# A graph network: chunks of buckets before the sums of gathered tiles

### What does this kernel compute?

```python
# layer 0 (residual, over relu(layernorm(x)) = h0)
agg = segment_sum((h0 @ w_n)[src], dst)
x1  = x + relu(h0 @ w_s + agg)
h1  = relu(layernorm(x1))
# layer 1
att = sigmoid(h1[src] @ W_att[:d] + h1[dst] @ W_att[d:] + b_att)
agg = segment_sum((h1[src] @ W_msg + b_msg) * att, dst)
gi, gh = agg @ W_ih.T + b_ih, h1 @ W_hh.T + b_hh
r, z = sigmoid(gi_r + gh_r), sigmoid(gi_z + gh_z)
n = tanh(gi_n + r * gh_n)
out = x1 + batchnorm((1 - z) * n + z * h1)
```

### What was edited?

On TensorE the call of `sums` moves from the start of a part to its end: behind the chunk, and in layer 0 still ahead of `conv`. The overflow test, which stood at the start of part 116, now stands in part 123, at the first chunk of bucket group 6, and VectorE adds group 5 ahead of it. Group nodes start 8 parts later in layer 0. The general path gets one more wait.

```diff
-    SYNC = NG * SORT_EVERY + 4
+    SYNC_GROUP = min(g for g in range(NG) if CHUNK_AT[0][g * CPG[0]] >= NG * SORT_EVERY + 4)
+    SYNC_CHUNK = SYNC_GROUP * CPG[0]
+    SYNC = CHUNK_AT[0][SYNC_CHUNK]
...
-    NODES = [node_order(0, SYNC // 4 * 4), node_order(1, 0)]
+    NODES = [node_order(0, SYNC // 4 * 4 + 4), node_order(1, 0)]
...
         @block.vector
+            def check_buckets():
+                dve.wait_ge(dcol_ready, NG)
...
+                dve.wait_ge(flag_b, 5)
+                dve.wait_ge(acc_added[0], SYNC_GROUP)
+                bad_b = dve.value_load(bad_i[0:1, 1:2], min_val=0, max_val=1)
+                general(1, bad_b)
...
             for u in range(UEND[0]):
-                if u == SYNC:
-                    dve.wait_ge(dcol_ready, NG)
...
-                    general(1, bad_b)
...
                 for n in chunks_at(0, u):
-                    if n % CPG[0] == LAG[0] and n > CPG[0]:
+                    if n == SYNC_CHUNK:
+                        add_group(0, SYNC_GROUP - 1)
+                        check_buckets()
+                    elif n % CPG[0] == LAG[0] and n > CPG[0] and n != SYNC_CHUNK + LAG[0]:
                         add_group(0, n // CPG[0] - 1)
...
         @block.tensor
             for u in range(UEND[0]):
-                if u == SYNC:
-                    pe.wait_ge(flag_b, 5)
-                    bad_b = pe.value_load(bad_i[0:1, 1:2], min_val=0, max_val=1)
-                    general(1, bad_b)
                 if (m := at(0, u, 0)) is not None:
                     turn_h0(m)
-                if 0 <= u - 2 < VEND:
-                    sums(0, u - 2)
                 if (m := at(0, u, 3)) is not None:
                     project(m)
...
                     gather(0, n)
                     if n:
                         scatter(0, n - 1)
+                    if n == SYNC_CHUNK:
+                        pe.wait_ge(flag_b, 5)
+                        bad_b = pe.value_load(bad_i[0:1, 1:2], min_val=0, max_val=1)
+                        general(1, bad_b)
                     if n == NCHUNK[0] - 1:
                         scatter(0, n)
+                if 0 <= u - 2 < VEND:
+                    sums(0, u - 2)
                 if (m := at(0, u, 1)) is not None:
                     conv(m)
...
             for u in range(UEND[1]):
                 if (m := at(1, u, 0)) is not None:
                     gates(m)
-                if 0 <= u - 2 < VEND:
-                    sums(1, u - 2)
                 for n in chunks_at(1, u):
                     gather(1, n)
                     if n >= 2:
...
                         scatter(1, n - 1)
                         scatter(1, n)
+                if 0 <= u - 2 < VEND:
+                    sums(1, u - 2)
```

More of the change, by code:

```diff
@@ L707, in _ @@
             for u in range(UEND[0]):
-                if u == SYNC:
-                    act.wait_ge(flag_b, 5)
-                    bad_b = act.value_load(bad_i[0:1, 1:2], min_val=0, max_val=1)
-                    general(1, bad_b)
                 if (m := at(0, u, 2)) is not None:
@@ L719, in _ @@
                     keep_x(0, n)
+                    if n == SYNC_CHUNK:
+                        act.wait_ge(flag_b, 5)
+                        bad_b = act.value_load(bad_i[0:1, 1:2], min_val=0, max_val=1)
+                        general(1, bad_b)
                 if (m := at(0, u, 1)) is not None:
@@ L1213, in at @@
                 return NODE_AT[layer][u - back][0] if u - back in NODE_AT[layer] else None
+            def check_buckets():
+                dve.wait_ge(dcol_ready, NG)
+                v_.tensor_reduce(flags[:, 10:11], counts[:, 6], AX.X, ALU.max)
+                v_.tensor_reduce(flags[:, 11:12], counts[:, 7], AX.X, ALU.add).then_inc(flag_b, 1)
+                dve.wait_ge(flag_b, 1)
+                v_.tensor_scalar(flags[:, 12:13], flags[:, 10:11], float(P), None, ALU.is_gt)
+                v_.tensor_scalar(flags[:, 13:14], counts[:, 4, 0:1], flags[:, 11:12], float(E),
+                                 ALU.add, ALU.not_equal).then_inc(flag_b, 1)
+                dve.wait_ge(flag_b, 2)
+                v_.tensor_tensor(flags[:, 14:15], flags[:, 12:13], flags[:, 13:14], ALU.max).then_inc(flag_b, 1)
+                dve.wait_ge(flag_b, 3)
+                v_.tensor_tensor(flags[:, 15:16], flags[:, 14:15], flags[:, 5:6], ALU.is_gt)
+                v_.tensor_tensor(flags[:, 12:13], flags[:, 14:15], flags[:, 5:6], ALU.max).then_inc(flag_b, 1)
+                dve.wait_ge(flag_b, 4)
+                v_.tensor_copy(bad_i[:, 1:2], flags[0:1, 15:16])
+                v_.tensor_scalar(flags[:, 7:8], flags[:, 15:16], OFF, None, ALU.mult)
+                v_.tensor_copy(bad_i[:, 2:3], flags[0:1, 12:13]).then_inc(flag_b, 1)
+                dve.wait_ge(flag_b, 5)
+                dve.wait_ge(acc_added[0], SYNC_GROUP)
+                bad_b = dve.value_load(bad_i[0:1, 1:2], min_val=0, max_val=1)
+                general(1, bad_b)
             dve.wait_ge(agg_zeroed, 1)
@@ L1217, in _ @@
             general(0, bad)
-            made = 0
-            added = 0
             for u in range(UEND[0]):
-                if u == SYNC:
-                    dve.wait_ge(dcol_ready, NG)
[L1223 to L1241, removed]
-                    general(1, bad_b)
                 if (m := at(0, u, 2)) is not None:
@@ L1266, in _ @@
                 for n in chunks_at(0, u):
-                    if n % CPG[0] == LAG[0] and n > CPG[0]:
+                    if n == SYNC_CHUNK:
+                        add_group(0, SYNC_GROUP - 1)
+                        check_buckets()
+                    elif n % CPG[0] == LAG[0] and n > CPG[0] and n != SYNC_CHUNK + LAG[0]:
                         add_group(0, n // CPG[0] - 1)
-                        added += 1
                     if n == 0:
@@ L1387, in general @@
                                      ).then_inc(gen_mm[c // 2], 1)
+                    pe.wait_ge(gen_add[c // 2], gen_count(c) + (c == 2))
                     pe.nop()
```

### Where does the old version spend its time?

The page is one execution under the profiler, slowest core; times in us unless marked ns, Lnnn a source line. Parts: engine busy times, 40 slices in busy tenths (PEclk is TensorE's granted clock), DMA queues, the critical chain, the costliest instruction groups (busy, mean ns, idle before and its releaser), DMA issues. The chain is left out here.

```text
span 3920.0 us, 48070 instructions
## 1 busy us (share of the span) xinstructions
PE 2635.7 (67%) x16220; PEld 2424.7 (62%) x16220; DVE 2323.5 (59%) x5265; ACT 1074.9 (27%) x3071; POOL 2849.0 (73%) x2436
## 2 busy tenths in 40 slices
PE   1355655656777877777737777777777777777774
PEld 0355555645666767767726666666666666666664
DVE  8777777776655555554525555555556555555555
ACT  2000000000111111111104444444444444444444
POOL 4788777776577777777757777767777777777773
PEclk9777777877898989888957888888888888888887
DMA  6233333332477775665554332333323323333326
GB/s 159 63 62 55 58 54 48 56 52 53 55 84 88 84 91 83 82 80 81 77 94 104 71 71 66 67 67 69 67 63 72 70 64 67 67 66 71 67 57 165
DMA packets 304555, 290.84 MB, mean 74 GB/s; under 512 B 74187, under 2 KB 265736, under 8 KB 304074
## 3 DMA queue, kind: packets, MB, share of 16 engines
q0 software_dynamic: 77568, 160.16, 26.2%
q1 hardware_dynamic: 221252, 123.12, 15.4%
q10 hardware_dynamic: 5488, 4.45, 0.4%
HBM read 254.97 MB, written 34.23 MB: 74 GB/s over the span
## 5 line engine op out<-in xcount | busy, mean ns | idle before, releaser
L592 POOL DMA_INDIRECT rows<-h_table,srcT x1198 | 1435.6, 1198 | 490.5 <-issue 407.8
L597 POOL DMA_INDIRECT rows<-msg_table,srcT x1198 | 1373.9, 1147 | 485.2 <-issue 372.6
L1435 PE MATMUL ps<-selbuf,xbuf 128*128 128x256 f32 x2912 | 845.5, 437 | 430.3 <-DVE selbuf L1125 411.9
L1435 PEld LDWEIGHTS ps<-selbuf,xbuf 128*128 128x128 f32 x2912 | 596.8, 218 | 529.9 <-issue 447.7
L1401 PE MATMUL ps<-select,rows 128*128 128x128 f32 x4792 | 742.5, 308 | 269.3 <-DMA rows<-h_table,srcT 209.0
L1401 PEld LDWEIGHTS ps<-select,rows 128*128 128x128 f32 x4792 | 707.3, 222 | 311.5 <-DMA rows<-h_table,srcT 227.9
L1420 PE MATMUL ps<-table,obuf 128*128 128x128 f32 (+1 forms) x5824 | 815.1, 297 | 4.3 <-DVE obuf L1107 4.3
L1420 PEld LDWEIGHTS ps<-table,obuf 128*128 128x128 f32 x5824 | 780.8, 214 | 6.1 <-DVE obuf L1107 5.7
L687 ACT COPY xbuf<-ps 128x387 f32<-128x387 f32 (+2 forms) x434 | 225.2, 519 | 1918.5 <-PE ps L1420 1914.5
L1107 DVE TENSOR_TENSOR obuf<-slo_all,pcol 128x384 f32<-128x384 bf16 (+2 forms) x868 | 482.9, 597 | 13.3 <-PE ps L1420 13.1
L1088 DVE SCALAR_TENSOR_TENSOR select<-iota_c,dstW,select 128x128 f32<-128x128 f32 x1173 | 331.6, 345 | 234.1 <-ACT select L748 234.0
(11 more groups left out here) (206 smaller groups left out, 2024.0 us busy)
## 6 DMA issues: line engine op xcount, KB each, us to landing
slo_all<-slo_tab SPq DMA_DIRECT2D x182, 128.0 KB
slo_all<-slo_tab SPq DMA_DIRECT2D x238, 96.0 KB
rows<-h_table,srcT POOLq DMA_INDIRECT x1198
rows<-msg_table,srcT POOLq DMA_INDIRECT x1198
late<-ad_row SPq DMA_DIRECT2D x85, 128.0 KB, 3.3
msg_table<-msgb SPq DMA_DIRECT2D x98, 66.0 KB
table<-msg_table SPq DMA_DIRECT2D x14, 451.5 KB, 7.0
h_table<-table SPq DMA_DIRECT2D x7, 896.0 KB, 4.6
```

Of the source, the lines that this page charges most:

```text
L592: pool.indirect_dma_start(out=rows[:, s % 2, j, 0:D], out_offset=None, in_=h0_table, in_offset=bass.IndirectOffsetOnAxis(ap=srcT[:, s, j:j ...
L597: pool.indirect_dma_start(out=rows[:, s % 2, j, :], out_offset=None, in_=msg_table, in_offset=bass.IndirectOffsetOnAxis(ap=srcT[:, s, j:j ...
L1435: last = t.matmul(ps_acc, lhsT=x_of(layer, n)[:, i, 0:D], rhs=sel_of(layer, n)[:, i], start=(b == 0), stop=(b == NBK - 1))
```

### What were the times without the change?

| what | value |
|---|---|
| time, median of 3 | 3904.22 us |
| the profiled execution: its own time, its span | 3922.53 us, 3920.0 us |
| TensorE matmuls busy | 2635.7 us (67%) |
| VectorE busy | 2323.5 us (59%) |
| ScalarE busy | 1074.9 us (27%) |
| GpSimd busy (nearly all indirect DMAs) | 2849.0 us (73%) |
| TensorE before the scatter, waiting for VectorE's weighed selection | 411.9 us, 124 waits |
| TensorE before the sums, waiting for rows from the gathers of layer 0 | 209.0 us, 59 waits |
| TensorE before the gates of layer 1, waiting for VectorE's addition | 60.4 us, 22 waits |
| GpSimd waiting for sums to free its buffers, layers 0 and 1 | 82.8 us and 112.6 us |
| the longest pause of GpSimd before a gather of layer 0 | 27.0 us |

### What happened to the run time?

The kernel now needs 2.2% more time.

The changed kernel takes 3993.19 us (median of 4 runs, 3982.39 to 3996.44), the kernel before, run beside it, 3907.82 us (median of 4). The ratio is 1.0215, with a 95% interval of 1.0179 to 1.0252: slower by about 85 us, outside the predicted range. The two profiled executions differ by 73 us (3922.53 and 3995.16 us): the one of the kernel before took longer than its median.

The account below looks back on a forecast made before the run. Bounds: TensorE-VectorE exchange around the sort, then GpSimd's gathers in layer 0; the TensorE-ScalarE-VectorE loop in layer 1. Layer 0 +18 us, test about 0, layer 1 +38 and -20 us: +36 us, 3940 us, range 3880 to 3985 us.

Parts of the forecast that it names:

- the cost of a hand-over: Layer 1: gates wait for 0.41 us of addition and two hand-overs, about 0.8 us, in 48 of 70 steps.
- The term for layer 1: Layer 1: gates wait for VectorE's addition in 48 of 70 steps, +38 us; sums filling the other 22 waits, -20 us.
- The credit of 20 us: Layer 1: 22 steps already waited for the addition (60.4 us); sums can fill up to 1 us of each, -20 us.
- putting the sums last is nearly the same as delaying every sum by one chunk: Both layers: since parts follow one another, only what stands between two dependent steps changes besides; no size of its own.
- +18 us forecast: Layer 0 before the test: TensorE waits after about 27 nodes' convolutions, 1.3 us each, half reaching the path: +18 us.
- the half: Layer 0: half of the 1.3 us waits at about 27 nodes reach the path beside the sort.
- later nodes cost nothing: Layer 0 after the test: later nodes hide behind GpSimd's gathers, so no term was charged for them.
- The test, forecast at about 0: Overflow test: passed seven parts later, but GpSimd is also seven parts further, so about 0.

### Why was the prediction wrong?

The kernel was forecast slower, by 36 us at 3940 us, and is slower by 85 us at 3993 us. The direction was right, and so was the cost of a hand-over; the sizes of both layers were not.

**The main cause.** Layer 1 is bounded by a loop through TensorE, ScalarE and VectorE that spans two parts. One round goes from a scatter that waited for VectorE to the next fetch, and from that fetch, past a second one, to the next scatter that waits. The second leg took 9.1 us before and after. The first, worked out from the timelines between 2180 and 3800 us, grew from 4.9 to 5.4 us, and a round from 14.0 to 14.5 us; layer 1 went from 1827.8 to 1880.5 us. Before, this leg held the gates and then the next part's sums. The change put the sums that follow the scatter there instead, ahead of the gates: where they are a step's last five tiles, the gates now wait for them and for VectorE's addition. With only these five tiles of seventeen late the layer took 1882.3 us, and with only them put back ahead of the chunk 1752.3 us (whole kernel: 0.9888 of before, where the change has 1.0215).

**The term for layer 1 failed: +38 us less 20 us, measured +53 us.** The charge of 0.8 us for each hand-over from TensorE to VectorE and back was about right. The 59 waits before the gates between 2200 and 3800 us are 47.6 us, 0.8 each. In the 37 rounds of that stretch whose first leg holds the last five tiles, such a wait and the gates, it takes 6.11 us on the average; before, a first leg with four tiles and the gates and without a wait took 5.45 us (65 rounds). Two other steps failed.

- The credit of 20 us, sums filling the 22 waits (60.4 us) for the addition, did not come. There are now 70 such waits, 77.3 us in all, because the addition itself waits for the late sums.
- The step "putting the sums last is nearly the same as delaying every sum by one chunk", which put the sums themselves at nothing, was wrong. In 24 rounds of the changed kernel the first leg holds four tiles and the gates, as before, and no wait; it takes 6.22 us against 5.45 us, about 18 us in all, for which the forecast had no term. They run the same matmuls more slowly: the four tiles take 1.8 us on the average, where they took 1.1 us.

**The same step was wrong in the other direction too.** Late sums are a gain where they leave the first leg. With the three earlier quarters late and the last one early, that leg took 4.5 us and the layer was 75 us shorter than before; with the sums of odd parts early and of even parts late it took 3.8 us, 112 us shorter. The prediction saw the loop, but did not ask of each quarter in which leg it stood.

**Layer 0 lost by the mechanism that was forecast, but more: +18 us forecast, +28 us measured, +30 us against the kernel with the test alone moved (1896.3 us).** The sums had filled TensorE's turnaround between a node's convolution and the turn of its normed block; up to 1080 us its waits there rose from 23.1 to 46.9 us. With the convolution put back ahead of the sums they fell to 28.4 us and the layer from 1926.8 to 1883.4 us. The forecast had 27 waits of 1.3 us, half of them on the path. The 25 waits grew by 0.95 us each, and the layer lost at least all of these 24 us: the half was the mis-sized factor. That later nodes cost nothing held: between 1200 and 2000 us GpSimd issued without waiting for anyone, while TensorE waited 73.7 us before the turn. VectorE's new waits before its addition (56.8 us up to 1080 us) looked like a cause and were none: with them gone layer 0 took 1934.8 us.

**The test, forecast at about 0, is worth about -14 us.** With the test alone moved the kernel took 0.9964 of before (0.9944 to 0.9983, so 7 to 22 us). The 27.0 us pause of GpSimd became 17.1 us there and 12.3 us in the changed kernel. That the shorter pause makes the 14 us is not shown, as layer 0 was only 2.5 us shorter in the profile of that run.

The clock has its part in layer 1. The granted clock of the whole run hardly moved (0.833 to 0.832), but in layer 1 the same 7900 matmuls were busy 1324.3 us before, 1342.1 us in the changed kernel and 1261.1 us with the last quarter first. In single stretches it shows plainly: after a wait of 3.9 us the changed kernel ran the scatter (2.90 us for six matmuls, against 1.46 us at full speed), the sums and half of the gates at 1.2 GHz, 5.8 us in all (2764.29 to about 2770.1 us); in the kernel before, after a wait as long, it was 3.5 us (2865.88 to about 2869.4 us). The Trainium skill, "TensorE: Matmul & The Clock Gate", in the part on what is actually happening, says that the throttled state is the default and activity releases it. The traces agree as far as they go: the six matmuls of a scatter took 2.90 us after a wait of 3.9 us and, in the kernel with the sums of odd parts early, 1.53 us after one of 1.2 us. How much of the 53 us is clock and how much is order was not separated; 18 us of it is longer busy time.

What stays open is why the clock came back later in some orders than in others, as in the 24 rounds above. That the earlier quarters win 75 us only when the last one stays early has its reason in the first leg: in the kernel with only the last quarter late it often holds that quarter and the next part's early one, nine tiles and the hand-over in 7.3 us, while its other rounds are shorter; the mean is 5.4 us, as in the changed kernel. There TensorE idled 36 us more than in the changed one and was busy 33 us less; no run held the clock fixed.

### What carries over to other kernels?

For every piece of work that can move, ask whether it stands between an engine's wait for another engine and the thing that the other engine waits for next. There it lengthens the loop, at the slower clock that followed the waits here, while between that thing and the next wait it can cost nothing: up to nine tiles of sums stood there and that leg stayed at about 9 us. Time both legs before and after, as work that moves in can take the place of work that moves out. The parity of the parts mattered because the loop spans two of them. A new wait of 57 us in the list of waits, as VectorE's before its addition in layer 0, is no cost until its removal shortens the stage.

### What was unexpected of the hardware?

The mean granted clock of the whole run hid that of the stage. Through layer 1 it was 0.83 to 0.88 over five orders of the same matmuls, and their busy time went from 1258.4 to 1342.1 us, 84 us, without one instruction more or less. GpSimd's gathers kept their pace through it all (median 945 ns each, with 0.30 us between them where nothing held them).
